# Projections of 192 inputs: the contraction split 128 + 64, with the 64-row parts in pairs, in place of 96 + 96

### What is the reference?

```python
# first block's experts: 8 experts, top 2, capacity 180 for each group of 576 tokens
expert_in = jnp.einsum('gsec,gsd->egcd', dispatch, xg)          # d = 192
h = jax.nn.relu(jnp.einsum('egcd,edf->egcf', expert_in, wi))    # f = 768
expert_out = jnp.einsum('egcf,efd->egcd', h, wo)
out = jnp.einsum('gsec,egcd->gsd', combine, expert_out)
...
# second block's attention: 12 heads of 64, diagonal left out
qkv = x @ W_qkv                                                 # 192 -> 3 * 768
q, k, v = jnp.split(qkv, 3, axis=-1)
q, k, v = (to_heads(q), to_heads(k), to_heads(v))
dots = jnp.einsum('bhid,bhjd->bhij', q, k) * scale[None, :, None, None]
dots = jnp.where(diag[None, None], -jnp.inf, dots)
scores = jax.nn.softmax(dots, axis=-1)
out = jnp.einsum('bhij,bhjd->bhid', scores, v)
...
h = h + _L0_ffn_ref(_layernorm(h, axis=-1), L0_ffn_w_router, L0_ffn_wi, L0_ffn_wo)
h = h + _L1_attn_ref(_layernorm(h, axis=-1), L1_attn_W_qkv, L1_attn_scale, L1_attn_W_out, L1_attn_b_out)
```

### What was edited?

The 192 inputs are split into rows 0 to 127 and rows 128 to 191. The first part is one matmul over 128 partitions. The second is a matmul over 64 partitions; its inputs and weights lie on partitions 0 to 63 for half of the work and on 64 to 127 for the other half, and the two are issued alternately into different PSUM banks. For the experts the 64 rows stand in SBUF twice: a second transfer per slice of gathered rows copies columns 128 to 191 again, so that the transposes turn out both copies. For the second block the layer norm writes the columns of its second half in two pieces, so that one transpose puts the first half's and the second half's last 64 features on the two halves of the partitions. The weights are loaded in more pieces to match: 6 transfers in place of one for each expert's first layer, 4 in place of one for `qkv1_w`. The V1 units now hold tokens of all four sequences, and unit H signals its first bank pair after its six full matmuls and four of the short ones.

```diff
...
-        moe_wi = sb("moe_wi", [HT, 2, EXPERTS, FF])
+        moe_wi_a = sb("moe_wi_a", [128, EXPERTS, FF])
+        moe_wi_b = sb("moe_wi_b", [128, EXPERTS, FT // 2, 128])
+        xe = sb("xe", [128, 2, SLOTS])
...
-        qkv1_w = sb("qkv1_w", [HT, 2, 3, HEADS * D1])
+        qkv1_a = sb("qkv1_a", [128, 3, HEADS * D1])
+        qkv1_b = sb("qkv1_b", [128, 3, HEADS * D1])
...
-        xe_tok = view(R0, SLOT_P, SLOTS // SLOT_P, DIM)
-        xe = view(R3, HT, 2, SLOTS)
+        xe_tok = view(R0, SLOT_P, SLOTS // SLOT_P, 256)
...
+        z1 = view(R2, HT, HALF, 2 * DIM)
+        x1_a = view(R1, 128, GT)
+        x1_b = view(R1 + GT, 128, CH)
+        x1_late = view(R1 + CH, 128, 2, CH)
...
         def to_empty(key_):
...
+        def values_of(hp, w):
...
+            return v1[hp % 2].rearrange("p (c w t) a d -> p c w t (a d)", c=2, w=2)[:, :, w]
...
                 for i in range(3):
-                    sp.dma_start(xe_tok[:, 4 * i:4 * i + 4], exp_v[:, 4 * i:4 * i + 4]).then_inc(experts_in[i], 16)
+                    sp.dma_start(xe_tok[:, 4 * i:4 * i + 4, 0:DIM], exp_v[:, 4 * i:4 * i + 4]).then_inc(experts_in[i], 16)
+                    sp.dma_start(xe_tok[:, 4 * i:4 * i + 4, DIM:256], exp_v[:, 4 * i:4 * i + 4, 128:DIM]).then_inc(experts_in[i], 16)
...
             for e in range(EXPERTS):
-                pool.dma_start(moe_wi[:, :, e], a["moe_wi"][e]).then_inc(w_moe, 16)
+                pool.dma_start(moe_wi_a[0:HT, e], a["moe_wi"][e, :, 0]).then_inc(w_moe, 16)
+                pool.dma_start(moe_wi_a[HT:128, e], a["moe_wi"][e, 0:128 - HT, 1]).then_inc(w_moe, 16)
+                for r, cols, at, n in ((0, 0, 0, 2), (0, 4, 2, 1), (64, 2, 0, 2), (64, 5, 2, 1)):
+                    pool.dma_start(moe_wi_b[r:r + 64, e, at:at + n].rearrange("p a b -> p (a b)"),
+                                   a["moe_wi"][e, 128 - HT:HT, 1, cols * 128:(cols + n) * 128]).then_inc(w_moe, 16)
                 pool.dma_start(moe_wo[:, e], a["moe_wo"][e]).then_inc(w_moe, 16)
-            pool.dma_start(qkv1_w[:], a["qkv1_w"]).then_inc(w_l1, 16)
+            pool.dma_start(qkv1_a[0:HT], a["qkv1_w"][:, 0]).then_inc(w_l1, 16)
+            pool.dma_start(qkv1_a[HT:128], a["qkv1_w"][0:128 - HT, 1]).then_inc(w_l1, 16)
+            for r in (0, D1):
+                pool.dma_start(qkv1_b[r:r + D1], a["qkv1_w"][128 - HT:HT, 1]).then_inc(w_l1, 16)
...
-                copy(("XT", 1), xe[:, :, 480:960], slot(("XT", 1))[0:HT, :, 0:480])
+                copy(("XT", 1), xe[:, :, 480:960], slot(("XT", 1))[:, :, 0:480])
...
-                chunk(("LN", 2, 1), 1)
+                copy(("LN", 2, 1), x1_late, c288(("LN", 2, 1), 128))
...
                 def values1(hp):
-                    copy(("V1", hp, 1), v1[hp % 2][:, 4:8],
-                         slot(("V1", hp, 1))[0:T72, 0, :].rearrange("p (j a d) -> p j a d", j=4, a=2))
+                    copy(("V1", hp, 1), values_of(hp, 1), slot(("V1", hp, 1))[0:T72, :, 0:256].rearrange("p c (t x) -> p c t x", t=2))
...
                 for i in (0, 2):
-                    copy(("XT", i), xe[:, :, 480 * i:480 * i + 480], slot(("XT", i))[0:HT, :, 0:480])
+                    copy(("XT", i), xe[:, :, 480 * i:480 * i + 480], slot(("XT", i))[:, :, 0:480])
                 for e in range(EXPERTS + 1):
                     if e < EXPERTS:
...
-                        nc.vector.tensor_scalar(hid[e % 2][:, 4:6].rearrange("p j n -> p (j n)"),
-                                                slot(("H", e, 1))[:, 0, 0:2 * CAP], 0.0, None, ALU.max)\
+                        nc.vector.tensor_scalar(hid[e % 2][:, 4:6], slot(("H", e, 1))[:, :, 0:CAP], 0.0, None, ALU.max)\
...
-                    ln_apply(h, tm_z, part)
+                    n_ln[0] += 1
+                    dve.wait_ge(rstd_ready, g * 12 + n_ln[0])
+                    for j in TILES_OF[part]:
+                        i = j % HALF
+                        for to, of in (((0, slice(0, DIM)),) if part == 0 else
+                                       ((DIM, slice(128, DIM)), (256, slice(0, 128)))):
+                            ins = nc.vector.tensor_scalar(z1[:, i, to:to + of.stop - of.start], h[:, j, of],
+                                                          mean[:, j:j + 1], rstd[:, j:j + 1], ALU.subtract, ALU.mult)
+                    ins.then_inc(ln_ready, 1)
                     if part == 0:
-                        chunk(("LN", 2, 0), 0)
+                        copy(("LN", 2, 0), x1_a[:, 0:CH], slot(("LN", 2, 0))[:, 0, 0:CH])
...
                 def values1(hp):
-                    copy(("V1", hp, 0), v1[hp % 2][:, 0:4],
-                         slot(("V1", hp, 0))[0:T72, 0, :].rearrange("p (j a d) -> p j a d", j=4, a=2))
+                    copy(("V1", hp, 0), values_of(hp, 0), slot(("V1", hp, 0))[0:T72, :, 0:256].rearrange("p c (t x) -> p c t x", t=2))
...
                 for i in range(3):
-                    pe.wait_ge(experts_in[i], g * 16 + 16)
+                    pe.wait_ge(experts_in[i], g * 32 + 32)
                     s = begin(("XT", i))
-                    for hf in range(2):
-                        for c in range(4):
-                            ins = nc.tensor.transpose(s[0:HT, hf, c * SLOT_P:(c + 1) * SLOT_P],
-                                                      xe_tok[:, 4 * i + c, hf * HT:(hf + 1) * HT], ident[0:SLOT_P, 0:SLOT_P])
+                    for c in range(4):
+                        cols = slice(c * SLOT_P, (c + 1) * SLOT_P)
+                        nc.tensor.transpose(s[:, 0, cols], xe_tok[:, 4 * i + c, 0:128], ident[0:SLOT_P, 0:SLOT_P])
+                        ins = nc.tensor.transpose(s[:, 1, cols], xe_tok[:, 4 * i + c, 128:256], ident[0:SLOT_P, 0:SLOT_P])
                     ins.then_inc(psum_filled, 1)
-                def hidden(e, part):
-                    s = begin(("H", e, part), [("XT", i) for i in range(((e + 1) * CAP - 1) // 480 + 1)])
-                    for f in (range(0, 4) if part == 0 else range(4, 6)):
-                        for hf in range(2):
-                            ins = nc.tensor.matmul(s[:, (f % 4) // 2, (f % 2) * CAP:(f % 2 + 1) * CAP],
-                                                   moe_wi[:, hf, e, f * 128:(f + 1) * 128],
-                                                   xe[:, hf, e * CAP:(e + 1) * CAP], start=(hf == 0), stop=(hf == 1))
-                    ins.then_inc(psum_filled, 1)
...
+                def hidden(e):
...
+                    turned_ = [("XT", i) for i in range(((e + 1) * CAP - 1) // 480 + 1)]
+                    s = [begin(("H", e, 0), turned_)]
+                    place_of = ((0, 0, 0), (0, 0, 1), (0, 1, 0), (0, 1, 1), (1, 0, 0), (1, 1, 0))
+                    cols = slice(e * CAP, (e + 1) * CAP)
+                    for f, (part, bank, at) in enumerate(place_of):
+                        if f == 4:
+                            s.append(begin(("H", e, 1)))
+                        nc.tensor.matmul(s[part][:, bank, at * CAP:(at + 1) * CAP], moe_wi_a[:, e, f * 128:(f + 1) * 128],
+                                         xe[:, 0, cols], start=(at == 0), stop=False)
+                    for f in (0, 2, 1, 3, 4, 5):
+                        part, bank, at = place_of[f]
+                        r = 64 * bank
+                        ins = nc.tensor.matmul(s[part][:, bank, at * CAP:(at + 1) * CAP], moe_wi_b[r:r + 64, e, 2 * part + at],
+                                               xe[r:r + 64, 1, cols], start=False, stop=(f not in (0, 2)))
+                        if f in (3, 5):
+                            ins.then_inc(psum_filled, 1)
...
                 for e in range(EXPERTS + 1):
...
-                        hidden(e, 0)
-                        hidden(e, 1)
+                        hidden(e)
...
+                def turn_wide(s, c):
...
+                    for j in range(HALF):
+                        ins = nc.tensor.transpose(s[:, 0, j * HT:(j + 1) * HT], z1[:, j, 256 * c:256 * c + 128], ident[0:HT, 0:HT])
+                    for j in range(HALF if c else 0):
+                        ins = nc.tensor.transpose(s[:, 1, j * HT:(j + 1) * HT], z1[:, j, 128:256], ident[0:HT, 0:HT])
+                    ins.then_inc(psum_filled, 1)
...
                 pe.wait_ge(ln_ready, g * 12 + 5)
-                turn_tile(begin(("LN", 2, 0)), 0, tm_z)
-                pe.wait_ge(w_l1, 80)
...
-                def values1(hp, c, s):
+                turn_wide(begin(("LN", 2, 0)), 0)
+                pe.wait_ge(w_l1, 128)
...
+                def values1(hp, w, s):
...
                     cols = slice(hp * 128, (hp + 1) * 128)
-                    for t in range(4):
-                        at = (4 * c + t) * T72
-                        for hf in range(2):
-                            ins = nc.tensor.matmul(s[0:T72, 0, t * 128:(t + 1) * 128],
-                                                   fm_x[:, hf, at:at + T72], qkv1_w[:, hf, 2, cols],
-                                                   start=(hf == 0), stop=(hf == 1))
```

(33 more changed lines are left out.)

### What did one profiled run look like?

How to read it: one execution, slowest core, us unless ns; L and a number is a source line. 1 busy time by engine, 2 the same in 40 slices (tenths; PEclk the granted TensorE clock), 3 DMA queues, 4 the chain that set the end, 5 groups by cost and what they waited for, 6 DMA issues and landing times.

```text
span 8000.7 us, 170002 instructions
## 1 busy us (share of the span) xinstructions
PE 6503.6 (81%) x66768; PEld 5618.4 (70%) x66768; DVE 3676.2 (46%) x8889; ACT 2536.5 (32%) x9008; POOL 1630.3 (20%) x1850
## 2 busy tenths in 40 slices
PE   6788887888878788887978878788787887878878
PEld 5677676776767777676767767777677676776767
DVE  3353553535535354353643536445354453544535
ACT  2142332324323242231423314234142341423414
POOL 3112121121212212122130221203112031121311
PEclk8788888888888898887988879889798897988979
DMA  4000000000000000000000000000000000000000
GB/s 110 21 8 15 7 9 21 8 17 5 9 21 8 20 3 10 20 8 21 2 13 16 8 21 2 18 11 8 21 1 19 11 9 21 1 20 9 9 21 4
DMA packets 118089, 117.27 MB, mean 15 GB/s; under 512 B 47292, under 2 KB 106530, under 8 KB 117132
## 3 DMA queue, kind: packets, MB, share of 16 engines
q1 hardware_dynamic: 99676, 61.22, 2.9%
q0 software_dynamic: 16016, 43.50, 2.0%
q10 hardware_dynamic: 1536, 0.79, 0.0%
HBM read 57.83 MB, written 40.82 MB: 12 GB/s over the span
## 4 chain that ended last, share of the span: by engine, by line
PE 47%; issue 35%; POOL 6%; DVE 6%; ACT 3%; DMA 2%; SPq 0%; DVEq 0%; POOLq 0%; ACTq 0%
PE ps L1236 7%; PE ps L1299 6%; PE ps L1387 6%; PE ps L1247 6%; PE ps L1324 5%; PE ps L1405 5%; PE ps L1271 4%; PE ps L1256 3%; POOL arena L653 2%; POOL expert_rows L645 2%; ACT arena L397 1%; PE ps L1216 1%; POOL rstd L598 1%; PE ps L1294 1%; PE ps L1380 1%
## 5 line engine op out<-in xcount | busy, mean ns | idle before, releaser
L701 ACT COPY arena<-ps 72x512 f32<-72x512 f32 (+4 forms) x720 | 389.8, 542 | 2347.4 <-PE ps L1216 1413.6
L894 DVE COPY arena<-ps 72x576 f32<-72x576 f32 (+6 forms) x832 | 496.2, 596 | 1076.6 <-PE ps L1380 328.1
L397 ACT ACTIVATE arena<-ps,negmax 108x144 f32<-108x144 f32 x2048 | 750.7, 381 | 591.6 <-DVE negmax L951 591.6
L1216 PE MATMUL ps<-ident,arena 96*96 96x96 f32 x1344 | 222.0, 328 | 765.8 <-DVE arena L879 636.3
L1216 PEld LDWEIGHTS ps<-ident,arena 96*96 96x96 f32 x1344 | 168.8, 169 | 830.4 <-DVE arena L879 513.8
L598 POOL TENSOR_TENSOR rstd<-var_eps,minus_half 96x3 f32<-96x3 f32 x192 | 168.9, 880 | 2820.3 <-DVE var_eps L872 2779.9
L405 ACT ACTIVATE arena<-ps,negmax 72x144 f32<-72x144 f32 x1536 | 559.2, 370 | 490.4 <-DVE negmax L1051 489.1
L620 POOL TENSOR_TENSOR arena<-arena,mix_in 96x432 f32<-96x432 f32 x512 | 568.1, 1133 | 526.1 <-PE ps L1299 292.7
L1271 PE MATMUL ps<-arena 72*32 72x72 f32 x18432 | 498.5, 241 | 78.7 <-DVE arena L894 34.6
L1299 PE MATMUL ps<-arena 97*108 97x144 f32 (+1 forms) x4096 | 543.8, 285 | 11.6 <-ACT arena L701 11.6
L1271 PEld LDWEIGHTS ps<-arena 72*32 72x32 f32 x18432 | 439.9, 119 | 137.9 <-issue 73.1
(11 more groups left out here) (224 smaller groups left out, 12129.5 us busy)
## 6 DMA issues: line engine op xcount, KB each, us to landing
arena<-expert_rows SPq DMA_DIRECT2D x48, 360.0 KB, 5.1
result_rows<-arena SPq DMA_DIRECT2D x128, 96.0 KB
h<-arena SPq DMA_DIRECT2D x16, 432.0 KB, 4.1
out<-h SPq DMA_DIRECT2D x16, 432.0 KB, 3.9
result_rows<-arena SPq DMA_DIRECT2D x256, 19.5 KB
moe_wi<-in_moe_wi POOLq DMA_DIRECT2D x8, 576.0 KB, 14.8
moe_wo<-in_moe_wo POOLq DMA_DIRECT2D x8, 576.0 KB, 16.4
arena<-in_x SPq DMA_DIRECT2D x32, 96.0 KB, 3.1
```

Source lines behind the costliest of these rows:

```text
L397: ins = nc.scalar.activation(probs0[t % 3][0:RP, i, :], s[0:RP, i // 2, (i % 2) * TOK:(i % 2 + 1) * TOK], ACT.Exp, bias=negmax[t % 3][:, i ...
L894: nc.vector.tensor_copy(out_, in_).then_inc(to_empty(key_), 1)
L1216: ins = nc.tensor.transpose(s[0:HT, hf, (j % HALF) * HT:(j % HALF + 1) * HT], src[:, j, hf * HT:(hf + 1) * HT], ident[0:HT, 0:HT])
```

### How fast was the old version?

| | |
|---|---|
| time, median of 3 | 8006.39 us (7991.42 to 8029.5) |
| profiled execution, time / span | 8002.44 / 8000.7 us |
| TensorE busy, matmul / weight load | 6503.6 (81%) / 5618.4 us (70%) |
| VectorE, ScalarE, GpSimd busy | 3676.2 (46%), 2536.5 (32%), 1630.3 us (20%) |
| granted TensorE clock, mean | 0.861 |
| first layer of the experts, L1387 | 3072 matmul records, 502.4 us |
| Q1 and K1, L1466 | 1536 matmul records, 486.6 us |
| V1, L1457 | 3072 matmul records, 387.5 us |

### What did the forecast say?

TensorE was taken to bound the experts and the second block's attention. Net savings of 12.9 us a group gave 206 us over 16 groups, less 5 us for weight loads: 7805 us, between 7700 and 7910 us.

### Faster or slower?

The edit saved 2.9% of the run time.

The kernel takes 7777.03 us (median of 4 runs, 7769.41 to 7791.77) where the kernel before took 8005.92 us: a ratio of 0.9714, with a 95% interval from 0.9686 to 0.9741. The profiled execution of after has a span of 7790.0 us, 210.7 us less than that of before.

The account below looks back on a forecast made before the run.

Parts of the forecast that it names:

- the way to a slower kernel: Experts and second block's attention: 64-row pairs run in series, nothing is saved, time about 8050 us; chance of slower 0.03.
- TensorE bounds both stages: Experts and second block's attention: TensorE runs without a gap, so time taken from these matmuls leaves the kernel's end.
- A loss beside the perfect quarter: Split units: overlap is imperfect; 0.8 us per expert of 0.97, 0.33 per value unit of 0.47, 0.38 per query/key of 0.53.
- The experts' sum: Experts, per group: 8 x 0.8 = 6.4 us saved, less 0.7 us for the second transfer.
- 0.7 us for the second transfer of each slice: Start of the experts: the second transfer ahead of the first transposes costs 0.7 us per group.
- The attention's sum: Second block, per group: 12 x 0.33 + 10 x 0.38 = 7.8 us saved, less 0.6 us in the norm.
- The 0.6 us for three more VectorE operations: Second block's layer norm: three more VectorE operations cost 0.6 us per group.
- 5 us for the additional weight loads: Kernel start: 43 additional weight loads cost GpSimd about 0.6 us each, once, mostly before its first work; counted as 5 us.

### Why was the prediction right?

The prediction was 7805 us (7700 to 7910), from a sum of 12.9 us a group; measured were 7777.03 us, and 13.0 us a group in the traces (4.90 + 0.21 + 8.61 - 0.71). The mechanism held; that the sums agree to 0.1 us is luck, since the experts gave 0.8 us less than forecast, the attention with its norm 1.6 us more, and the stretch behind the attention, which had no term, took 0.7 us back.

**The main cause.** Two 64-row fp32 matmuls on opposite halves of the partitions run at the same time, so a contraction of 192 rows costs a full and half a matmul in place of two. With all six short matmuls of an expert put on the same half, their 12 records took 2.02 us, as much as 12 records of 128 rows (2.03 us); on the two halves they take 1.11 us. With that overlap gone in the experts alone the kernel took 7914.13 us in place of 7777.03. In the queries and keys, a 64-row matmul between two 128-row ones took 0.68 us, the same as its neighbour; as a pair, two take 0.59 us. So the way to a slower kernel that the prediction named, 64-row pairs that run in series, did not come about. (The 8050 us that it gave for that way hold some 18 us for changes of shape beyond its other terms, a price that it did not work out.) The Trainium skill states the rule in "TensorE: Matmul & The Clock Gate", in the section "Why this matters for your kernels": a matmul over few rows takes the time of a full one, and the gain is concurrency of tiles. It says so for 32 rows; the runs here agree for 64 (2.02 against 2.03 us).

**TensorE bounds both stages: right.** The prediction read that from starts without gaps. The time taken from the units came off the stages: the ten V1 steps and the ten Q1 and K1 steps became 0.40 us shorter each (3.98 to 3.58 and 4.22 to 3.82 us), and no engine's wait took their place.

**A loss beside the perfect quarter: right in kind.** The prediction took 0.8 us of a possible 0.97 per expert because the row pairs of the score unit overlapped imperfectly. It was 0.72. For V1 it was 0.37 us against 0.33, for Q1 and K1 0.38 against 0.38. But the overlap was not what fell short: inside a run, pairs of short records start as far apart as single long ones (153 ns in the experts, 243 ns in Q1 and K1), the second of a pair some 7 ns behind the first. The loss sits where the number of rows changes. In the experts the last step of the long records, onto the first short one, takes 246 ns in place of 153, and the step behind the first short pair 257; in Q1 and K1 the two steps take 336 and 347 ns in place of 243 (medians of all units of the trace after). So a change between 128-row and 64-row matmuls costs about 0.2 us, half of it ahead of the change and half behind it, and it does not grow with the length of the unit. An expert has one change more than before, which is the whole of 6 x 153 ns less 0.72 us. A V1, Q1 or K1 unit loses only 0.1 us or less, because its short records run into the score unit, which is of 64 rows itself, without a longer step. The Trainium skill, "TensorEngine Tiling (Array Packing)", section "Key Properties", says that changing the tiling mode drains the engine; the traces agree with that and show the size.

**The experts' sum: 5.7 us a group forecast, 4.9 measured.** The term that was too large is the gain per expert, 8 x 0.8 against 8 x 0.72 us. The other, 0.7 us for the second transfer of each slice, is about right by its net effect: the first transpose comes 0.5 us later and the transposes spread over 0.75 us more, but 0.4 us comes back in the first two experts, which start later and run less of their work at the lower clock (their first layers take 6.19 us in place of 8.03, 1.84 less where two experts save 1.44). Taking the transfer away gave 0.6 us a group between scatter and gather.

**The attention's sum: 7.2 us a group forecast, 8.8 measured with its norm (8.61 + 0.21).** The 20 steps from the first score unit to the 21st gave 8.02 us (78.75 to 70.73 us in the sixth group) where the forecast's ten value units and ten query or key units make 7.1. Two things are in that difference: a value unit gained 0.04 us more than forecast, and the score unit behind each projection became 0.03 us shorter, which had no term. The 0.6 us for three more VectorE operations was the term that was wrong in its net: the second half's normalizing does take 1.53 in place of 0.96 us, but the first half's transposed copy shrank from 0.75 to 0.46 us and its transposes from 1.20 to 0.74, and the stretch from gather to bias ended 0.2 us sooner. The prediction counted what was added in the norm and left out what was removed.

The timeline of VectorE before, in the sixth group's norm, first half's copy and second half's normalizing:

```profile
2806.09 0.75 DVE L894 COPY arena<-ps 96x576 f32<-96x576 f32 x1 [1.29 <-PE ps L1216]
...
2812.16 0.96 DVE L879 TENSOR_SCALAR arena<-h,mean,rstd 96x192 f32<-96x192 f32 x3 [0.96 <-POOL rstd L598]
```

and after:

```profile
2733.60 0.46 DVE L911 COPY arena<-ps 128x288 f32<-128x288 f32 x1 [0.83 <-PE ps L1484]
...
2739.37 1.53 DVE L1067 TENSOR_SCALAR arena<-h,mean,rstd 96x64 f32<-96x64 f32 x6 [0.96 <-POOL rstd L616]
```

**5 us for the additional weight loads: nothing.** GpSimd issued until 96.3 us in place of 75.1, but its first work waited for VectorE until 98.8 us before, 23.7 us of idle time into which the 43 issues fit. The timeline of GpSimd before, then after:

```profile
74.57 0.52 POOL L587 DMA_DIRECT2D fc_b<-in_fc_b  x1
98.78 0.88 POOL L598 TENSOR_TENSOR rstd<-var_eps,minus_half 96x3 f32<-96x3 f32 x1 [23.69 <-DVE var_eps L872]
```

```profile
95.79 0.52 POOL L605 DMA_DIRECT2D fc_b<-in_fc_b  x1
96.37 1.73 POOL L616 TENSOR_TENSOR rstd<-var_eps,minus_half 96x3 f32<-96x3 f32 x2
```

The stretch behind the attention, which the change does not touch, differs by +0.7 us between the two traces, and kernels that leave it alone scatter by as much (270.6 to 273.1 us). The 18 us between the traces' difference (211) and that of the medians (229) lie inside the spread of the runs, 7769 to 7792 and 7991 to 8030 us.

### What carries over to other kernels?

Where a contraction leaves 64 rows over a multiple of 128, as 192 does, and TensorE bounds the stage, split it into full 128-row matmuls and a rest of 64 rows, and give the rest a partner on the other half of the partitions; the partner is the whole gain, and without one the rest costs what a full matmul costs. Count about 0.2 us for each change between the two shapes, so gather the short matmuls of a unit behind its long ones, and where the next unit is of 64 rows too, let them run into it. Before pricing a stage that feeds it, count also what the new layout removes there, and check on the trace whether an added issue falls into idle time.

### What did the runs show of the hardware that was not expected?

The halves need not alternate strictly: in V1, four records of one half ahead of four of the other took the same 2.32 us with the score unit behind them as alternating ones, while in the experts runs of six cost more (1.52 in place of 1.11 us). The two differ in columns as well (128 and 180), so the length at which it begins to cost is not shown. A pair also forms across units: with each short matmul put right behind its own long one, the last 64-row matmul of a query unit ran beside the first score matmuls, which began within 10 ns of it.

A stage that begins behind an idle TensorE has more than one length: the attention of the kernel before took 111.7 or 114.4 us with the same instructions, as the granted clock went from 0.50 to 1.00 some 3 us sooner or later at its start and was at 0.50 again for a shorter or longer while near its end. Over 16 groups that alone moves a total by up to 43 us (16 x 2.7, an estimate), more than several terms of this sum. With the experts' change alone ten of the 16 groups had no second stretch at 0.50, and the attention, whose matmuls were untouched, took 111.76 us on the mean in place of 113.56. So a part of what a change gives can come from the clock in another stage, and need not add up with other changes.
